# Keys and values from f16 pairs, reciprocals spread by GpSimd, another order of exponentials, and cross-attention edges moved into their neighbours

## The edit

In both cross-attentions the context and the weights of keys and values are split into f16 pairs (high and low part) by GpSimd, and each f32 product becomes three f16 products. The weights of the second one are split after the self-attention. Two f32 contexts instead of three are held, with three split ones beside them. The reciprocals are still taken by VectorE, a step earlier, and GpSimd spreads them over the heads. In xa0 the exponentials run in another order, GpSimd weighs two of the four chunks, and VectorE weighs the other two as it copies them out of PSUM, by a turned copy of group_prob that is loaded for it. ScalarE copies the queries earlier in xa0. The products of the tables for the state-space block move from the head of the feed-forward into the last steps of the self-attention. The transposes of the last four feed-forward tiles get banks of their own, and the keys and values of the second cross-attention's first sequence are projected between them and the transposes back. Six pieces of expert weights move from xa1 to la.

```diff
+        contexts = [ctx_t[:, 0:DC * KEYS], ctx_t[:, DC * KEYS:2 * DC * KEYS]]
+        gp_turned = [spare[:, 1024:1280], spare[:, 1280:1536]]
+        cross_w = spare[:, 2048:3072].bitcast(F16)
+        wk_pair = [cross_w[:, o:o + 512] for o in (0, 512)]
+        wv_pair = [cross_w[:, o:o + 512] for o in (1024, 1536)]
+        context_pairs = [kbuf[:, 2048:3072], kbuf[:, 3072:4096], gateT[:, 0:512].bitcast(F16)]
...
         LA_EXTRA = EXPERTS * PIECES - LA_PIECES - INNER_STEPS
         w_parts, x_rows, y_rows = t["w_parts"], t["x_rows"], t["y_rows"]
 
...
                 load_context("xa1", b)
...
-            for k in range(SEQS + 4):
+            for k in range(XA1_STEPS):
+                if k == 0:
+                    load_context("xa1", 2)
+                if k + 3 < SEQS:
+                    load_context("xa1", k + 3)
                 pass_piece(XA1_PIECES + 2 * k)
                 pass_piece(XA1_PIECES + 2 * k + 1)
-                if 1 <= k < SEQS - 2:
-                    load_context("xa1", k + 2)
...
-            def cross(st):
+            def cross(st, opening=False):
                 g, w = G[st], W[st]
-                wq, wk, wv = kc(w["wq"], D), kc(w["wk"], D), kc(w["wv"], D)
+                wq = kc(w["wq"], D)
+                wk, wv = [[kc(part, D) for part in pair] for pair in (wk_pair, wv_pair)]
                 prev = G[PREV[st]]
                 pe.wait_ge(*loaded[st])
-                if st == "xa1":
+                if st == "xa1" and not opening:
                     hold(pe, prev["xt"], TILES)
 
                 def context(b):
-                    return contexts[b % 3].rearrange("p (c n) -> p c n", c=DC)
+                    return [context_pairs[b % 3][:, o:o + 512].rearrange("p (c n) -> p c n", c=DC) for o in (0, 512)]
 
                 def project_keys(b):
                     c = context(b)
-                    pe.wait_ge(ctx_loaded[b % 3], ctx_count(st, b))
+                    if b == 0:
+                        pe.wait_ge(w_split, 1 + 2 * (st == "xa1"))
+                    hold(pe, g["c_split"], b + 1)
                     if b <= 2:
                         hold(pe, g["k_copied"], b)
                     else:
                         hold(pe, g["pt_act"], 2 * b - 5)
                     for hf in range(2):
                         for k in range(DC):
-                            last = pe.matmul(AB[:, hf * KEYS:(hf + 1) * KEYS], wk[:, k, hf * P:(hf + 1) * P],
-                                             c[:, k, :], start=k == 0, stop=k == DC - 1)
+                            last = split_product(AB[:, hf * KEYS:(hf + 1) * KEYS],
+                                                 [part[:, k, hf * P:(hf + 1) * P] for part in wk],
+                                                 [part[:, k, :] for part in c], k == 0, k == DC - 1)
                     last.then_inc(g["k_projected"].sem, 1)
...
                 def project_values(b):
                     c = context(b)
+                    if b == 0:
+                        pe.wait_ge(w_split, 2 + 2 * (st == "xa1"))
                     if b <= 1:
                         hold(pe, g["v_summed"], b)
                     else:
                         hold(pe, g["pt_dve"], 2 * b - 3)
                     for kt in range(2):
                         for k in range(DC):
-                            last = pe.matmul(AB[:, 512 + kt * D:512 + (kt + 1) * D], c[:, k, kt * P:(kt + 1) * P],
-                                             wv[:, k, :], start=k == 0, stop=k == DC - 1)
+                            last = split_product(AB[:, 512 + kt * D:512 + (kt + 1) * D],
+                                                 [part[:, k, kt * P:(kt + 1) * P] for part in c],
+                                                 [part[:, k, :] for part in wv], k == 0, k == DC - 1)
                     last.then_inc(g["v_projected"].sem, 1)
...
                 def turn_probs(b, s, chunks):
                     pr = probs[:, s * 2048:(s + 1) * 2048].rearrange("p (n k) -> p n k", n=PAIRS)
                     for c in chunks:
-                        hold(pe, g["weighted"], 4 * b + c + 1)
+                        if st == "xa1":
+                            hold(pe, g["weighted"], 4 * b + c + 1)
+                        elif c % 2 == 0:
+                            hold(pe, g["weighted"], 2 * b + c // 2 + 1)
+                        else:
+                            hold(pe, g["powered"], 8 * b + c + 5)
...
+                if opening:
+                    pe.wait_ge(prep_act, 1)
+                    project_keys(0)
+                    project_values(0)
+                    return
+
                 def step(k):
 
                     if k == 0:
-                        project_keys(0)
                         if st == "xa0":
+                            project_keys(0)
                             turn_first_rows()
                         project_queries(0)
                     elif live(k, 0, SEQS):
                         if k % 2 == 0:
                             project_queries(k // 2)
                         project_keys(k)
-                    if live(k, 1, SEQS):
+                    if live(k, 1, SEQS) and (st == "xa0" or k > 1):
                         project_values(k - 1)
                     if live(k, 3, SEQS):
-                        turn_reciprocals(k - 3)
                         turn_probs(k - 3, (k - 3) % 2, (2,))
                     if k % 2 == 1 and live(k, 5, SEQS):
...
                     if live(k, 3, SEQS):
                         turn_probs(k - 3, (k - 3) % 2, (3,))
+                        turn_reciprocals(k - 3)
...
+                def join_tables(part):
+
+                    bw, ct = kc(W["ssm"]["bw"], D), kc(W["ssm"]["ct"], D)
+                    fwd, inv = kc(W["four"]["fwd"], D), kc(W["four"]["inv"], D)
+                    at, a, b = ((0, bw, fwd), (512, inv, ct))[part]
+                    pe.wait_ge(*loaded["ssm"])
+                    pe.wait_ge(*loaded["four"])
+                    hold(pe, g["pt_copied"], 2 * TILES)
+                    for m in range(DC):
+                        for k in range(DC):
+                            last = pe.matmul(AB[:, at + m * D:at + (m + 1) * D], a[:, k, m * P:(m + 1) * P], b[:, k, :],
+                                             start=k == 0, stop=k == DC - 1)
+                    if part == 1:
+                        last.then_inc(prep_mm, 1)
+
...
                         mix_values(k - 2)
+                    if st == "sa" and k in (TILES + 1, TILES + 2):
+                        join_tables(k - TILES - 1)
...
                 pe.matmul(M[:, 8:9], W["four"]["sines"], W["ssm"]["a"], start=True, stop=True).then_inc(prep_mm, 1)
-                bw, ct = kc(W["ssm"]["bw"], D), kc(W["ssm"]["ct"], D)
-                fwd, inv = kc(W["four"]["fwd"], D), kc(W["four"]["inv"], D)
-                for at, a, b in ((0, bw, fwd), (512, inv, ct)):
-                    for m in range(DC):
-                        for k in range(DC):
-                            last = pe.matmul(AB[:, at + m * D:at + (m + 1) * D], a[:, k, m * P:(m + 1) * P], b[:, k, :],
-                                             start=k == 0, stop=k == DC - 1)
...
                     hold(pe, g["relued"], 16 * (c + 1))
-                    hold(pe, g["resid"], i)
+                    if i < 4:
+                        hold(pe, g["resid"], i)
+                    out = M[:, 256:512] if i < 4 else S[:, (i - 4) * 512:(i - 4) * 512 + D]
                     for hh in range(DC):
-                        last = pe.transpose(M[:, 256 + hh * P:256 + (hh + 1) * P], unit_sums[:, c, hh, at:at + P], ident)
+                        last = pe.transpose(out[:, hh * P:(hh + 1) * P], unit_sums[:, c, hh, at:at + P], ident)
...
                 turn(3)
                 for i in range(4, TILES):
                     back(i)
-                    if i > 4:
-                        turn(i - 1)
-                turn(TILES - 1)
+                cross("xa1", opening=True)
+                for i in range(4, TILES):
+                    turn(i)
...
-                def exps(b, s, pairs):
-                    for n in pairs:
-                        hold(act, g["masked"], 8 * b + n + 1)
+                def exps(b, s):
+                    for i, n in enumerate(PAIR_ORDER):
+                        hold(act, g["masked"], 8 * b + i + 1)
...
                     pairs = range(PAIRS)
                     if live(k, 2, SEQS):
                         if st == "xa0":
-                            exps(k - 2, k % 2, pairs)
...
+                    if k % 2 == 1 and live(k, 1, SEQS) and st == "xa0":
+                        copy_queries(k // 2)
...
                     if live(k, 3, SEQS):
-                        copy_reciprocals(k - 3, (k - 3) % 2)
                         copy_probs(k - 3, (k - 3) % 2, 2)
                     if k % 2 == 0 and live(k, 6, SEQS):
                         copy_turned(g, k // 2 - 3)
```

(185 more changed lines are left out.)

6 lines of the change are left out of this document (1 added, 5 removed).

## The program it belongs to

```python
# first cross-attention (the second has no mask and no group_prob)
q = split_heads(layernorm(x) @ wq + bq)      # 16 x 64 rows
k = split_heads(ctx @ wk + bk)               # ctx: 16 x 256 rows x 256
v = split_heads(ctx @ wv + bv)
attn = softmax(q @ k.T / 4 + (mask - 1) * 1e9) * group_prob
x = x + (attn @ v) @ wo + bo
# feed-forward: counts of each expert over all tokens, then
x = x + sum_e relu(h @ we[e].T + be[e]) * counts[e] / total     # h = layernorm(x)
```

## Baseline

| what | before |
| --- | --- |
| median of 3 runs | 1047.24 us (1043.77 to 1048.77) |
| the profiled execution's own time | 1052.08 us |
| its span in the profile | 1050.2 us |
| busy PE / DVE / ACT / POOL | 817.6 / 536.8 / 439.2 / 395.2 us |
| granted TensorE clock, mean of the run | 0.862 |
| first cross-attention, 40 to 280 us with part of sa: PE busy, clock | 214.15 of 240 us, 0.94 |
| feed-forward, 280 to 420 us: PE busy, clock | 105.73 of 140 us, 0.82 |
| second cross-attention, 420 to 560 us: PE busy, clock | 126.19 of 140 us, 0.98 |
| GpSimd, 128x512: cast to f16, subtraction from the f32 (mean) | 640 ns, 1183 ns |

### One profiled run, no edit

The page is one execution under the profiler, slowest core; times in us unless marked ns, Lnnn a source line. Parts: engine busy times, 40 slices in busy tenths (PEclk is TensorE's granted clock), DMA queues, the critical chain, the costliest instruction groups (busy, mean ns, idle before and its releaser), DMA issues.

```text
span 1050.2 us, 20657 instructions
## 1 busy us (share of the span) xinstructions
PE 817.6 (78%) x6944; PEld 599.7 (57%) x6944; DVE 536.8 (51%) x1429; ACT 439.2 (42%) x1523; POOL 395.2 (38%) x565
## 2 busy tenths in 40 slices
PE   3999997699779568999974545676553999999990
PEld 2777775588654226888853423565441566666660
DVE  2677876468734443777763765766241332233322
ACT  1666775246514225676750012666201333333320
POOL 2656655524468746254544334123432000000005
PEclk9999998889879878999996756777556999999995
DMA  8321117312332535244432003011193055243004
GB/s 293 112 61 48 55 52 275 108 54 91 122 121 71 191 99 183 109 152 152 142 121 81 0 0 100 22 41 41 61 370 135 21 183 183 83 164 113 11 26 121
DMA packets 63892, 114.69 MB, mean 109 GB/s; under 512 B 6320, under 2 KB 20400, under 8 KB 63152
## 3 DMA queue, kind: packets, MB, share of 16 engines
q1 hardware_dynamic: 55632, 103.15, 29.5%
q10 hardware_dynamic: 6624, 6.03, 1.8%
q0 software_dynamic: 1536, 4.20, 1.3%
HBM read 79.02 MB, written 34.34 MB: 108 GB/s over the span
## 4 chain that ended last, share of the span: by engine, by line
PE 50%; DVE 15%; POOL 13%; ACT 10%; issue 8%; DMA 3%; SPq 0%; ACTq 0%; DVEq 0%; POOLq 0%; another core or an unknown queue 0%
ACT probs L1158 6%; POOL probs L1368 4%; PE ps L590 4%; PE ps L999 4%; PE ps L1001 4%; PE ps L1000 4%; PE ps L542 4%; PE ps L554 3%; PE ps L606 3%; PE ps L1022 2%; PE ps L1024 2%; PE ps L1023 2%; PE ps L1011 2%; DMA piece_in<-in_w 1%; PE ps L847 1%
## 5 line engine op out<-in xcount | busy, mean ns | idle before, releaser
L1343 POOL TENSOR_TENSOR piece_out<-piece_in,piece_out 128x512 f16<-128x512 f32 x96 | 113.5, 1183 | 7.7
L2027 DVE TENSOR_TENSOR probs<-ps,ctx_t 128x512 f32<-128x512 f32 x46 | 29.6, 686 | 154.2 <-PE ps L1001 154.2
L1368 POOL TENSOR_TENSOR probs<-probs,gp 128x512 f32<-128x512 f32 x64 | 82.5, 1319 | 56.1 <-ACT probs L1102 56.1
L1509 POOL DMA_INDIRECT pt<-y_rows,neg x16 | 15.4, 962 | 233.7 <-DMA y_rows<-vbuf 229.1
L1308 POOL TENSOR_TENSOR var<-mv,half 128x1 f32<-128x1 f32 x48 | 9.7, 202 | 225.4 <-DVE mv L1525 138.6
L590 PE MATMUL ps<-pack_const,probs 128*128 128x128 f32 x512 | 76.5, 284 | 7.6 <-issue 3.9
L1342 POOL CAST piece_out<-piece_in 128x512 f16<-128x512 f32 x96 | 61.5, 640 | 45.2 <-DMA piece_in<-in_w 44.6
L590 PEld LDWEIGHTS ps<-pack_const,probs 128*128 128x128 f32 x512 | 59.0, 145 | 24.5 <-issue 15.3
L999 PE MATMUL ps<-arena,qbuf 128*128 x184 | 70.7, 384 | 0.0
L1000 PE MATMUL ps<-arena,qbuf 128*128 x184 | 70.5, 383 | 0.0
L1001 PE MATMUL ps<-arena,qbuf 128*128 x184 | 70.4, 383 | 0.0
(11 more groups left out here) (262 smaller groups left out, 1993.5 us busy)
## 6 DMA issues: line engine op xcount, KB each, us to landing
piece_in<-in_w SPq DMA_DIRECT2D x96, 256.0 KB, 2.9
w_parts<-piece_out SPq DMA_DIRECT2D x96, 256.0 KB, 2.0
arena<-w_parts SPq DMA_DIRECT2D x8, 3072.0 KB, 12.7
ctx_t<-in_ctx SPq DMA_DIRECT2D x22, 256.0 KB, 3.0
x_rows<-piece_out SPq DMA_DIRECT2D x1, 2944.0 KB, 14.3
qbuf<-x_rows ACTq DMA_DIRECT2D x23, 128.0 KB, 2.6
y_rows<-vbuf ACTq DMA_DIRECT2D x23, 128.0 KB, 1.7
arena<-in_xa SPq DMA_DIRECT2D x2, 1282.0 KB, 7.4
```

What stands on the lines that cost most here:

```text
L1343: pool.tensor_tensor(both[:, PIECE:], src, both[:, 0:PIECE], ALU.subtract).then_inc(piece_split, 1)
L1368: pool.tensor_tensor(p, p, gw, ALU.mult).then_inc(g["weighted"].sem, 1)
```

## Forecast, written ahead of the run

The prediction took TensorE as the limit, or next to it, in both cross-attentions, with a GpSimd loop beside it in the first. Its terms, 21 + 16 + 6 + 2 - 3 = 42 us, gave 1005 us, range 985 to 1028.

## Timing with the edit

Change in run time: -1.1%.

The changed kernel takes 1035.61 us (median of 4 runs, 1034.80 to 1036.63), the kernel before 1047.76 us (median of 4 runs beside them, 1043.77 to 1048.77). The ratio is 0.9892 with a 95% interval from 0.9863 to 0.9920: faster by 1.1%, 12 us of the forecast 42 us. The profiled span went from 1050.2 to 1033.1 us.

| stretch | before, us | after, us | difference |
| --- | --- | --- | --- |
| start to the first score of the first cross-attention | 27.62 | 31.49 | +3.9 |
| its first to its last score | 143.63 | 139.08 | -4.6 |
| last score to the first product of the self-attention | 24.34 | 20.83 | -3.5 |
| self-attention and feed-forward, to the first score of the second cross-attention | 207.28 | 206.70 | -0.6 |
| its first to its last score | 133.39 | 126.77 | -6.6 |

What follows compares the result with a forecast made beforehand.

Steps and rivals of the forecast that it cites:

- 21 us from the first cross-attention: First cross-attention (xa0): steps fall from 9.65 to 8.35 us, 16 steps giving 21 us.
- 16 from the second: Second cross-attention (xa1): steps fall from 9.0 to 8.0 us, giving 16 us.
- the feed-forward's tail: End of the feed-forward: xa1's first keys and values, moved in between its last transposes, save about 6 us.
- earlier tables: Tables for the state-space block, joined earlier, save about 2 us.
- at the start: First weight and context splits, 1.8 us each, ahead of xa0's first projections, cost about 3 us.
- The step that failed: Both cross-attentions: TensorE is the limit or next to it; in xa0 a GpSimd loop runs beside it.
- about the same load, but an earlier start: GpSimd in xa0: loses two weighings (2.6 us), gains context split (0.64 + 1.18 us) and spreading (0.7 us).
- not 1.2: Both cross-attentions: two cheaper projections per sequence, each 1.30 us instead of 1.89, give back 1.2 us.
- The way to the other side that was named: In xa1 GpSimd, some 6.9 us per step, falls behind; steps 9.7 us, time 1056 us; slower had chance 0.06.

## Looking back

### Why the prediction was right in its direction and wrong in its size

The forecast was 1005 us (985 to 1028): 21 us from the first cross-attention, 16 from the second, 6 from the feed-forward's tail, 2 from earlier tables, less 3 at the start. Measured: 1047.76 to 1035.61 us.

**The step that failed: that TensorE is the limit, or next to it, in both cross-attentions.** It holds in the second. In the first it does not, and in its steady steps the f16 products are worth nothing. Ten of its steps took 96.64 us before and 96.17 us after, with TensorE busy 91.50 and then 84.44 us of them. With a fourth f16 product added to each three, which gives TensorE the time of the f32 products back (busy 91.36 us), the same ten steps again took 96.17 us. A busy share of 95% was read as a limit; it was work that fits beside a loop of other engines. This is the main cause of the outcome: of the 21 us forecast for the first cross-attention its trace shows 4.6, and the 16.4 us that are missing are the largest part of the error.

**What set those steps instead.** Two loops, each through an engine that worked in the order of its program. In even steps (every second one) GpSimd spread the reciprocals, split the next context (0.61 + 1.16 us) and added the bias before it weighed, and took the root of the variance behind the weighing, while TensorE waited 0.89 us for the normalised rows. With the split moved to the end of GpSimd's step alone, even steps fell from 10.05 to 9.23 us, ten steps to 92.09 us, the kernel to 1029.90 us. In odd steps TensorE could not turn the next probabilities before ScalarE had copied the keys out of the same bank, behind eight exponentials. With the keys copied after four of them, and VectorE's first chunk after four masks, odd steps fell from 9.19 to 8.28 us, ten steps to 89.19 us, the kernel to 1027.09 us; which of the two copies did it was not tried. With both changes of order ten steps took 87.56 us and the kernel 1024.99 us. In that order the f16 saving may count after all: TensorE was busy 82.01 us of the ten steps, and the fourth product's 6.92 us on top would make 88.9 us by addition, which is an estimate and was not tried. The prediction had weighed GpSimd by its load ("about the same load, but an earlier start") and not by its order: the load did fall (62.65 to 57.19 us in ten steps), but the start of the weighing did not come early enough to shorten the loop. The Trainium skill, page "TensorE: Matmul & The Clock Gate", in the table at its head, gives ScalarE, VectorE and GpSimd strict first-in-first-out queues; the trace agrees: the first weighing began at 108.42 us, when the bias ahead of it ended, 0.99 us after its exponentials had ended (106.94 + 0.49 = 107.43 us).

**What the cheaper products gave.** In the second cross-attention, where TensorE did set the steps, two of them went from 17.98 to 17.08 us. With the fourth product its stretch from first to last score rose from 126.8 to 134.3 us and the kernel from 1035.61 to 1043.09 us. So the cheaper products are worth 7.5 us by that stretch and by the medians, about 4.5 by the ratios to the kernel before (0.9935 against 0.9892, each within 0.3%): somewhere between two fifths and three fifths of the gain of 12 us. The mechanism was right there, and the term of 16 us, of which the stretch shows 6.6, was too large for two reasons. A projection in f32 holds the chain mostly for 1.73 us, not the 1.89 us of its timeline row (only the first of every second step holds it for 1.92), and three f16 products hold it for 1.31, so 0.84 us or little more per sequence are saved and not 1.2. Two f32 projections in the chain of the kernel before, keys and then values:

```profile
460.21 1.73 PE ps L542 x8
461.94 1.73 PE ps L554 x8
```

And not all of that counts (with the fourth product 1.74 us more work per two steps made them 1.10 us longer), since the next limit is close: with one product instead of three, steps at the full clock still took 8.31 to 8.44 us against 8.54. On the price itself, the Trainium skill, page "FP8 and Floating Point Precision", section "TensorE Precision Notes", says that a true f32 product makes four passes through the array; the trace agrees, with four f16 products (16 x 0.109 = 1.74 us) as dear as the f32 projection (1.73 us).

**What the rest of the gain is.** Even with the fourth product the kernel is faster than before, ratio 0.9935 (0.9916 to 0.9953). Its trace has that between the second cross-attention's last score and the state-space block (21.6 us instead of 27.8), between the first one's last score and the self-attention (22.3 instead of 24.3; 20.8 with three products), and in the first and last steps of the first one (2.5 of the 3.0 us by which its stretch is shorter). The prediction had none of these. Six pieces of weights put back into the second one's last steps returned 2.8 of the 6.2 us, and left the ratio of the kernel at 0.9892. The remaining 3.4 us and the other two gains were not taken apart.

**The edges.** The feed-forward's tail was to give 6 us and gave 1.4 (its last expert products ended 3.3 us earlier than before, the first score of the second cross-attention came 4.8 us earlier). The first keys left the end of the stage, but they waited 3.50 us for GpSimd's split, and the transposes back of the last four tiles waited for them. The earlier tables were to give 2 us, and up to the first expert product they gave 3.3: it came 108.4 us after the first product of the self-attention, where it had come after 111.7. The expert products lost that again. From the start of the first to the end of the last they took 78.2 us instead of 74.1, and between 77.8 and 79.5 us in the six other kernels with the change. Before, TensorE joined the tables right ahead of them, and their first 11 us had a mean granted clock of 1.00; now it stood idle there for 3.16 us, and the clock was 0.73 (0.72 to 0.86 in the other six, which lost as much at 0.86). TensorE's busy time in them grew by 2.9 of the 4.2 us; what the rest is, and that the moved tables are the cause, no run shows. The start was to cost 3 us and cost 3.9 in this trace, but 2.1 in the one with the six pieces put back, whose first cross-attention is the same: one weight split and one context split stand ahead of the first keys. Behind that, GpSimd stood still until the third context landed, 14.2 us after its issue, behind four weight loads.

**The way to the other side that was named**, GpSimd falling behind in the second cross-attention, did not come: its steps fell to 8.54 us with GpSimd busy 80.57 of 110 us. The prediction gave GpSimd some 6.9 us per step there; the pieces, the split and the spreading that it names add up to 6.2 us by its own prices, and ten steps had it busy 64.29 us.

### What to carry to other kernels

A busy share near 95% does not make an engine the limit of a pipelined step: look at what each of its waits ends with, and ask whether the step would change if its work did; a run with a little more of that work answers it. When work moves to another engine, count where it stands in that engine's order and not only how long it takes, since the next step waits for whatever stands behind it. A bank that two users share is freed by the copy that empties it, so place that copy ahead of long work that nobody waits for.

### What the runs showed of the hardware

With less work on TensorE the kernel was slower, and not faster, in one run. With one product instead of three for keys and values TensorE idled 1.64 us in the middle of a step. In at least every second step of the first cross-attention the mean granted clock was 0.80 to 0.88, where the changed kernel has 1.00, and in one at 0.85 four products behind the idle time took 1.91 us instead of 1.03, near the pace of the lower level (1.2 instead of 2.4 GHz). A step at 0.99 took 9.69 us, one at 0.85 took 10.70 us, and the whole run 1047.54 us. In the step at 0.99 TensorE idled 1.64 us at the same place too. It is one run, and why the grant fell in some steps and not in others stays open.

The granted clock at the start of a stage also went with what TensorE did just ahead of it. The first 11 us of the feed-forward's expert products had a mean clock of 1.00 in the kernel before, where TensorE had joined tables without a pause right ahead of them, and of 0.73 in the changed kernel, where it had idled for 3.16 us instead; all expert products took 74.1 and 78.2 us. The clock alone does not explain that loss: in two other kernels with the change it was 0.86 there, and the products took 78.2 and 78.4 us.
